# Preparing the experts of a mixture layer in the stage before it

### What is the reference?

```python
# in: x (2, 512, 128); 8 experts, top 2, FFN = 512; rmsnorm(x, w) = x * rsqrt(mean(x*x) + EPS) * w
residual = hidden_states
h = rmsnorm(hidden_states, rms1_w)
h = mamba_block(h, ...)            # a scan over 512 steps, 16 states, 256 channels
h = residual + h                   # h1 in the kernel
residual = h
h = rmsnorm(h, rms2_w)             # hn in the kernel
...
router_logits = hs @ router_w      # moe_block, hs = h as (1024, 128)
rw = jax.nn.softmax(router_logits.astype(jnp.float32), axis=-1)
top_w, sel = jax.lax.top_k(rw, TOP_K)
for e in range(N_EXPERTS):
    w_e = jnp.where(sel == e, top_w, 0.0).sum(axis=-1)
    ye = jax.nn.silu(hs @ Wg[e]) * (hs @ Wu[e]) @ Wd[e]
    out = out + w_e[:, None] * ye
```

### Which lines change?

In Mamba's last items the square, mean and scaling of `hn` for batch 0 are done, and the high and low parts of both experts' weights of turn 0 and of `hn` of batch 0 are made. TensorE runs four idle matmuls before the last projection and three after. MoE begins with the products of batch 0 while batch 1 is normalised. The loads of turn 1's weights stand ahead of the cross attention's loads. The choice is cut into four pieces after tiles 1, 3, 5 and 6, its transposes and copies come later, and passes 0 to 2 of turn 0 are weighed after tiles 13 to 15. GpSimd takes the low parts of hidden tiles 0 to 12 in turn 0. Two of Mamba's buffers move into places of the cross attention.

```diff
 # Mamba, sync:
+        experts.load(sp, d)
 # Mamba, tensor:
+            if i == 28:
+                pe.wait_ge(h1_done.sem, 1)
+                pe.wait_ge(*xsq_done.at(1, 1))
+                mm(ps[:, SPARE, :], C["mean_ones"], xsq[:, 0, :], start=True, stop=True).then_inc(ms_done.sem, 1)
...
-        pe.wait_ge(h1_done.sem, 1)
+        pe.wait_ge(*ln_done.at(1, 1))
+        for _ in range(4):
+            mm(ps[:, C_BANK, :], still[:, 0:P], still[:], start=True, stop=True)
         out_proj(1)
+        for _ in range(3):
+            mm(ps[:, C_BANK, :], still[:, 0:P], still[:], start=True, stop=True)
 # Mamba, scalar:
+            if i == 27:
+                ac.wait_ge(h1_done.sem, 1)
+                A(xsq[:, 0, :], h1[:, 0, :], ACT.Square).then_inc(xsq_done.sem, 1)
+            if i == 30:
+                ac.wait_ge(*ms_done.at(1, 1))
+                A(rn[:, 0, :], ps[:, SPARE, :], ACT.Ln, bias=C["eps"]).then_inc(ln_done.sem, 1)
+                ac.wait_ge(*ln_done.at(1, 1))
+                A(rn[:, 0, :], rn[:, 0, :], ACT.Exp, scale=-0.5).then_inc(r_done.sem, 1)
+        for e in range(2):
+            for k in range(3):
+                ac.wait_ge(weights.loaded[e].sem, 48)
+                A(experts.w_high[:, e, k, :], weights.all[:, e, k, :], ACT.Copy).then_inc(experts.w_high_done.sem, 1)
+        ac.wait_ge(*hn_done.at(1, 1))
+        A(experts.hn_high[:, 0, :], experts.hn[:, 0, :], ACT.Copy).then_inc(experts.hn_high_done.sem, 1)
 # Mamba, vector:
         times_c(ITEMS - 1)
+        dv.wait_ge(experts.loaded.sem, 48)
+        dv.wait_ge(*r_done.at(1, 1))
+        v.scalar_tensor_tensor(experts.hn[:, 0, :], h1[:, 0, :], experts.rms_w[:, 0:1], rn[:, 0, :], ALU.mult, ALU.mult).then_inc(hn_done.sem, 1)
         for k in range(2):
             skip(1, k)
...
+        dv.wait_ge(experts.hn_high_done.sem, 1)
+        v.tensor_tensor(experts.hn_low[:, 0, :], experts.hn[:, 0, :], experts.hn_high[:, 0, :], ALU.subtract).then_inc(experts.hn_low_done.sem, 1)
         residual(1)
 # Mamba, gpsimd, at its end:
+        for e in range(2):
+            for k in range(3):
+                pool.wait_ge(*experts.w_high_done.at(0, 3 * e + k + 1))
+                nc.gpsimd.tensor_tensor(experts.w_low[:, e, k, :], weights.all[:, e, k, :], experts.w_high[:, e, k, :], ALU.subtract).then_inc(experts.w_low_done.sem, 1)
 # MoE, sync:
+        cross.load_line(sp, d)
+        for e in range(2):
+            sp.wait_ge(*w_low_done.at(0, 3 * e + 3))
+            weights.load(sp, d, 1, e)
         cross.load(sp, d)
...
-        with sp.Fori(1, TURNS) as turn:
+        with sp.Fori(2, TURNS) as turn:
 # MoE, tensor, in turn 0 (n is the tile):
+    def bank_of(turn, n):
+        return 4 if is_turn(turn, 0) and n == 2 else 2 * (n % 2)
...
+                    if is_turn(turn, 0) and n == 2:
+                        pe.wait_ge(*hn_done.at(1, 2))
+                        logits(1).then_inc(logit_done.sem, 1)
                     product(ps[:, bank, :], GATE, e, j, hn_high[:, b, :], hn_low[:, b, :], True, True).then_inc(gate_done.sem, 1)
+                    if is_turn(turn, 0) and n == 0:
+                        mean_1()
+                        logits(0)
...
+                    if is_turn(turn, 0) and n == 3:
+                        bias_line()
+                    if is_turn(turn, 0) and n == 7:
                         pe.wait_ge(weight_done.sem, 1)
                         pe.wait_ge(cross.line_copied.sem, 2)
                         for tile in range(8):
...
 # MoE, scalar, before the tiles: square, Ln, Exp, hn_high for batch 1 alone, then
         ac.wait_ge(gate_step.sem, 2)
         A(G[1][:], G[0][:], ACT.Exp).then_inc(gate_step.sem, 1)
...
         nc.scalar.preload_act_table_set("silu_and_others")
 # MoE, vector, in body(turn), after hidden(n); PIECES = (1, 3, 5, 6), POOL_LOW = 12, weighed = n - 13 in turn 0:
+                if hid_done.any(turn, n) and not (is_turn(turn, 0) and n <= POOL_LOW):
...
                     hidden_low(turn, n - 1)
+                if is_turn(turn, 0) and n in PIECES:
+                    next(choice)
+                if weighed(turn, n) in passes(turn):
...
+                    weigh(turn, weighed(turn, n))
 # MoE, gpsimd, in body(turn):
+                if is_turn(turn, 0) and n < POOL_LOW:
+                    hidden_low(turn, n)
```

More of the change, by code:

```diff
@@ L70, in rms_steps, with __init__, sb, flow @@
     return [Flow(ctx.enter_context(nc.semaphore(f"rms_{what}")), 2) for what in ("square", "mean", "ln", "rstd", "scaled")]
-def build_mamba(nc, ctx, x, h1, weights, d, C):
+class ExpertPlaces:
+    def __init__(self, nc, ctx, weights, hn, total, C):
+        def sb(name, shape, dt=F32):
+            return ctx.enter_context(nc.sbuf_tensor("mo_" + name, shape, dt))
+        def flow(name, per=0):
+            return Flow(C["sems"].enter_context(nc.semaphore("mo_" + name)), per)
+        self.weights, self.hn, self.total = weights, hn, total
+        self.rms_w, self.router, self.order = sb("rms_w", [P, 1]), sb("router", [P, EXPERTS]), sb("order", [P, 8, EXPERTS])
+        self.hn_high, self.hn_low = sb("hn_high", [P, 2, SEQ], F32R), sb("hn_low", [P, 2, SEQ], F32R)
+        self.w_high, self.w_low = sb("w_high", [P, 2, 3, 4 * P], F32R), sb("w_low", [P, 2, 3, 4 * P], F32R)
+        self.loaded = flow("loaded")
+        self.hn_high_done, self.hn_low_done = flow("hn_high_done"), flow("hn_low_done")
+        self.w_high_done, self.w_low_done = flow("w_high_done", 6), flow("w_low_done", 6)
+    def load(self, sp, d):
+        for dst, src in ((self.rms_w, "rms2"), (self.router, "router"), (self.order, "order")):
+            sp.dma_start(dst[:], d[src]).then_inc(self.loaded.sem, 16)
+def build_mamba(nc, ctx, x, h1, weights, experts, cross, d, C):
     def sb(name, shape, dt=F32):
@@ L93, in build_mamba @@
     select = sb("select", [P, STATES, P], F32R)
-    b_flat = sb("b_flat", [P, 2, SEQ])
+    b_flat = cross.onehot[:, 0:SEQ], cross.line[:, 0:SEQ]
     xsq = sb("xsq", [P, 2, SEQ])
@@ L111, in build_mamba @@
     hc = sb("hc", [P, 3, 2, SEQ])
-    gated = sb("gated", [P, 2, 2, SEQ])
+    gated = cross.place["bias"][:].rearrange("p (b k) h w -> p b k (h w)", b=2)
     DECAY, SPARE, SUM, C_BANK = (0, 1, 2, 6), 3, 4, 7
@@ L131, in build_mamba @@
     ITEMS = 2 * STATES
-    BY_POOL = range(2, ITEMS - 2, 4)
+    BY_POOL = [2, 6, 10, 14, 18, 22, 26]
     BY_DVE = [i for i in range(ITEMS) if i not in BY_POOL]
@@ L162, in _ @@
                 sp.wait_ge(b_flat_done.sem, b + 1)
-                sp.dma_start(d["states"][b], b_flat[64:64 + 2 * STATES, b, :]).then_inc(b_out.sem, 16)
+                sp.dma_start(d["states"][b], b_flat[b][64:64 + 2 * STATES, :]).then_inc(b_out.sem, 16)
                 sp.wait_ge(b_out.sem, 16 * (b + 1))
@@ L321, in flat @@
         def flat(b, bank):
-            A(b_flat[64:64 + 2 * STATES, b, :], ps[64:64 + 2 * STATES, bank, :], ACT.Copy).then_inc(b_flat_done.sem, 1)
+            A(b_flat[b][64:64 + 2 * STATES, :], ps[64:64 + 2 * STATES, bank, :], ACT.Copy).then_inc(b_flat_done.sem, 1)
         def decay(i):
@@ L570, in load, with build_moe @@
         sp.dma_start(self.all[:, e, DOWN, :].rearrange("p (j d) -> p j d", j=4), expert(d["wd"], turn, e)).then_inc(self.loaded[e].sem, 16)
-def build_moe(nc, ctx, x, h1, x1, weights, cross, d, C):
+def build_moe(nc, ctx, x, h1, x1, weights, experts, cross, d, C):
     def sb(name, shape, dt=F32):
@@ L584, in build_moe @@
     ps = C["psum"]
-    rms_w = sb("rms_w", [P, 1])
-    router = sb("router", [P, EXPERTS])
-    order = sb("order", [P, 8, EXPERTS])
+    rms_w, router, order, hn, total = experts.rms_w, experts.router, experts.order, experts.hn, experts.total
+    hn_high, hn_low, w_high, w_low = experts.hn_high, experts.hn_low, experts.w_high, experts.w_low
     hsq = sb("hsq", [P, 2, SEQ])
     rn = sb("rn", [P, 2, SEQ])
-    hn = sb("hn", [P, 2, SEQ])
     G = [sb(f"gate{i}", [P, 8, EXPERTS]) for i in range(7)]
@@ L608, in build_moe @@
     spread = [flow(f"spread_{i}") for i in range(2)]
-    hn_high_done, hn_low_done = flow("hn_high_done"), flow("hn_low_done")
-    w_high_done, w_low_done = flow("w_high_done", 6), flow("w_low_done", 6)
+    hn_high_done, hn_low_done, w_high_done, w_low_done = experts.hn_high_done, experts.hn_low_done, experts.w_high_done, experts.w_low_done
     gate_done, up_done, silu_done = flow("gate_done", 16), flow("up_done", 16), flow("silu_done", 16)
@@ L634, in split_at @@
     def split_at(turn):
-        steps = {4 + k: (1, k) for k in range(3)}
+        steps = {} if is_turn(turn, 0) else {4 + k: (1, k) for k in range(3)}
         if not is_turn(turn, TURNS - 1):
@@ L639, in split_at, with weighed @@
         return steps
+    MEAN_BANK, LOGITS = 7, 6
+    def bank_of(turn, n):
+        return 4 if is_turn(turn, 0) and n == 2 else 2 * (n % 2)
+    PIECES = (1, 3, 5, 6)
+    def weighed(turn, n):
+        if is_turn(turn, 0):
+            return n - 13 if n >= 13 else None
+        return n // 4 - 1 if n % 4 == 3 else None
```

(122 more changed lines are left out.)

4 lines of the change are left out of this document (removed).

### What did one profiled run look like?

One profiled execution on the slowest core, in us unless ns is written; L12 is line 12 of the kernel. 1 busy time (PEld: TensorE's weight loads), 2 busy tenths in 40 slices (PEclk: granted clock), 3 DMA queues, 4 the chain that ended last, 5 costly groups with the idle time before them and its releaser, 6 DMA issues. The chain is left out here.

```text
span 1205.9 us, 26320 instructions
## 1 busy us (share of the span) xinstructions
PE 1110.2 (92%) x9641; PEld 709.4 (59%) x9641; DVE 935.4 (78%) x1379; ACT 844.9 (70%) x1344; POOL 669.2 (55%) x534
## 2 busy tenths in 40 slices
PE   9878689998767999999999999999999999999976
PEld 3323267876325666666666666667666666667641
DVE  3999687776547888878888787878888788878833
ACT  5655366664545787788877887788868887777844
POOL 1999345443426665756565565746565565646510
PEclk9999989999979999999999999999999999999997
DMA  5332062100204543545344443545334543535310
GB/s 165 105 95 100 18 193 81 35 27 1 105 1 100 144 122 80 129 105 147 86 103 119 127 121 76 131 121 127 92 102 115 138 105 87 135 75 129 87 51 18
DMA packets 81222, 117.46 MB, mean 97 GB/s; under 512 B 26003, under 2 KB 32594, under 8 KB 80714
## 3 DMA queue, kind: packets, MB, share of 16 engines
q1 hardware_dynamic: 80586, 115.03, 36.0%
q10 hardware_dynamic: 512, 0.80, 0.2%
HBM read 41.12 MB, written 0.72 MB: 35 GB/s over the span
## 5 line engine op out<-in xcount | busy, mean ns | idle before, releaser
L1787 POOL TENSOR_TENSOR st_sq_sum<-h 128x512 f32<-128x512 f32 x96 | 122.1, 1272 | 223.1 <-ACT h L1544 222.5
L1791 POOL TENSOR_TENSOR mo_w<-mo_w,x 128x512 f32<-128x512 f32 x96 | 122.7, 1278 | 101.7 <-DVE x L1662 101.6
L1676 DVE SCALAR_TENSOR_TENSOR st_turned<-banks,mo_w 128x1024 f32<-128x1024 f32 x96 | 117.6, 1225 | 70.8 <-ACT banks L1555 37.3
L1544 ACT ACTIVATE h<-banks 128x512 f32<-128x512 f32 x192 | 114.3, 597 | 72.4 <-PE banks L1387 68.3
L1407 PEld LDWEIGHTS banks<-st_wv,stream 128*128 128x128 f32 x768 | 100.7, 191 | 45.1 <-issue 44.4
L1448 PEld LDWEIGHTS banks<-st_p_blocks,st_vs 128*64 128x64 f32 x1536 | 81.2, 137 | 78.1 <-issue 73.9
L1793 POOL TENSOR_TENSOR mo_w<-mo_w,x 128x512 f32<-128x512 f32 x96 | 122.5, 1276 | 0.0
L1576 ACT ACTIVATE st_p_blocks<-banks 64x512 f32<-64x512 f32 x192 | 112.0, 583 | 3.2 <-PE banks L1436 0.8
L1800 POOL TENSOR_TENSOR mo_w<-st_prob,st_ri 128x512 f32<-128x512 f32 x96 | 100.4, 1045 | 15.1 <-DVE st_ri L1762 15.1
L1424 PE MATMUL banks<-st_k_blocks,st_qT 128*32 128x128 f32 x3072 | 103.8, 276 | 5.0 <-DMA st_k_blocks<-st_turned 4.9
L1395 PE MATMUL banks<-st_sq_sum,head_ones 128*128 128x512 f32 x192 | 100.2, 604 | 7.0 <-POOL st_sq_sum L1787 6.9
(11 more groups left out here) (243 smaller groups left out, 2731.5 us busy)
## 6 DMA issues: line engine op xcount, KB each, us to landing
st_qT<-st_turned SPq DMA_DIRECT2D x192, 128.0 KB, 2.3
st_k_blocks<-st_turned SPq DMA_DIRECT2D x384, 64.0 KB, 2.0
st_vs<-st_vn SPq DMA_DIRECT2D x96, 192.0 KB, 2.5
ma_b_rows<-state_rows SPq DMA_DIRECT2D x32, 256.0 KB, 3.6
st_w_raw<-in_w_qk SPq DMA_DIRECT2D x12, 512.0 KB, 4.9
st_vs<-st_vn SPq DMA_DIRECT2D x96, 48.0 KB, 2.1
mo_w_all<-gate_rows SPq DMA_DIRECT2D x1, 3072.0 KB, 12.9
st_wv<-in_w_v SPq DMA_DIRECT2D x12, 256.0 KB, 2.9
```

The source lines that it names most:

```text
L1544: A(sq[:, part, :], ps[:, part, :], ACT.Square).then_inc(sq_done.sem, 1)
L1676: v.scalar_tensor_tensor(turned[:, h % 4], NORM_BANK.unsqueeze(1).to_broadcast([P, 2, SEQ]), 1e12, cos_part[:, which], ALU.min, ALU.mult). ...
L1787: nc.gpsimd.tensor_tensor(sq_sum[:], sq[:, 0, :], sq[:, 1, :], ALU.add).then_inc(sq_summed.sem, 1)
L1791: nc.gpsimd.tensor_tensor(cos_part[:, which, 0, :], cos_part[:, which, 0, :], sin_part[:, 1, :], ALU.subtract).then_inc(add_done.sem, 1)
```

### What were the times without the change?

| | before |
|---|---|
| median of 3 runs | 1207.54 us (1204.22 to 1211.24) |
| the profiled execution, its time | 1207.73 us |
| its span | 1205.9 us |
| TensorE busy | 1110.2 us (92%) |
| VectorE busy | 935.4 us (78%) |
| ScalarE busy | 844.9 us (70%) |
| GpSimd busy | 669.2 us (55%) |
| mean granted TensorE clock | 0.977 of full speed |

### What happened to the run time?

Change in run time: -0.47%.

| | before | after |
|---|---|---|
| median of 20 runs each | 1210.29 us (1204.22 to 1216.3) | 1204.96 us (1202.17 to 1207.99) |
| the profiled execution, its time | 1207.73 us | 1204.46 us |
| its span | 1205.9 us | 1202.7 us |

The ratio is 0.9953, with a 95% interval of 0.9943 to 0.9964: the kernel is faster by 5.3 us between the medians, by 0.47%. The two profiled executions lie 3.2 us apart, so they show less than the medians do. The three runs that the forecast started from had a median of 1207.54 us; with twenty the kernel before stands at 1210.29, 2.75 us higher.

A forecast was written before the change was run, and what follows sets the result against it. The prediction took a chain from Mamba's residual to the first expert products, not one engine, as the bound. Net 9.5 - 1.3 - 1.5 - 0.5 = 6.2 us faster: 1201.3 us, range 1197 to 1206.

The forecast's parts named there:

- a lead of 9.5 us at tile 3: MoE turn 0: fourth tile starts near 155.3 instead of 164.76 us, 9.5 us sooner, with tiles 0 to 2 run meanwhile.
- 3.3 us given back: Losses taken off the 9.5 us at tile 3: 1.3 transposes and bias line, 1.5 TensorE waits, 0.5 Mamba's gating.
- the class within 0.5%: Outcome class for the whole kernel's time: within 0.5%, chance 0.40; faster by over 0.5% had 0.54, slower 0.06.
- the chain between Mamba's residual and the first products: Mamba to MoE: residual at 142.63 us, first product at 156.17; about 11.5 us of batch 1 work remain before tile 3.
- the ScalarE table load of 1.28 us: MoE's start, batch 1, after the residual: a table load at 143.82 us stays in the chain, 1.28 us.
- The mean of one batch: Batch 1's normalisation, after the residual: mean counted at 1.6 us of the about 11.5 us left.
- 0.5 us of delay at Mamba's gating: Mamba's end: the weight split's passes of 1.43 us may delay the gating by 0.5 us.
- GpSimd's passes over the weights: Mamba's last iterations: split passes of 1.43 us each end about 140 us and may delay the gating by 0.5.
- The strongest rival: Turn 0: GpSimd blocks VectorE 1.3 us ten times, losing 8.2 us and 5 more: 1212 us; slower class 0.06.
- transposes and bias line: MoE turn 0: they now run on a full TensorE instead of in idle time, giving back 1.3 us.
- 1.5 for waits: MoE turn 0: with two pairs of banks TensorE waits perhaps 1.5 us.
- the half clock: Kernel before, up to tile 3: TensorE 7.66 of 10 us busy at granted clock 0.71; full at 1.00 from 165.

### Why was the prediction right, and where its terms were not?

The forecast was 6.2 us faster: a lead of 9.5 us at tile 3, the fourth of the sixteen tiles of products in turn 0 (a turn is two experts), less 3.3 us given back. The lead is the time by which the same product starts sooner. Measured were 5.3 us between the medians (ratio 0.9953, 0.9943 to 0.9964). The median, 1204.96 us, lies inside the forecast range of 1197 to 1206, but the kernel before had meanwhile moved up as well, from 1207.54 us in three runs to 1210.29 in twenty. The gain is 0.47%: it fell into the class within 0.5%, which had been given 0.40, and not into the one above it, given 0.54, and the interval reaches into both.

The main cause of the outcome is the one it named: the preparation of the experts left the chain between Mamba's residual and the first products. They start 12.7 us sooner (143.43 instead of 156.17 us) and leave a lead of 4.9 us at the start of the next turn, where TensorE was full before and after. With the split of the weights alone put back behind Mamba's end the kernel took 1214.48 us, 9.2 us more than the changed kernel (both taken by their ratio to the kernel before), and more than the kernel before. Cutting the choice of experts, a chain of small VectorE steps, into pieces is needed as well: with the choice back in one run of steps ahead of the tiles the kernel took 1210.42 us, 5.4 more, though its trace shows only 3.1 of them in MoE. The two losses add up to more than the gain, so they are not shares of it. Three other parts of the change were not taken out one by one: the early normalisation of batch 0, the seven idle matmuls around the last projection, and the earlier loads of turn 1's weights.

- The lead at tile 3 was put at 9.5 us and was 12.5. The forecast kept the ScalarE table load of 1.28 us at MoE's start, which the change takes out: ScalarE's first operation there is the square, at 143.26 us. The mean of one batch took 1.02 us at full clock, not 1.6: that figure came from the kernel before, where four products took 3.27 us while the clock fell from full to half. The forecast also counted 0.5 us of delay at Mamba's gating, and the residual came 0.6 us sooner instead (142.05 against 142.63). That last difference is no finding: in four more executions of kernels with the same instructions on VectorE and TensorE up to there it came between 141.93 and 143.41 us.
- GpSimd's passes over the weights were expected to end about 140 us and to hold Mamba's gating up. They ended at 138.7 (130.82 and 7.88 us), and both gating products took 0.69 us, undisturbed.
- The strongest rival, ten holds of VectorE by GpSimd's low parts of the hidden tiles (tiles 0 to 11, as it turned out in the kernel, not 0 to 12) that cost the whole gain, did not come: TensorE had no wait for a hidden tile of VectorE in turn 0. Four steps of the choice were held, though: they took 1.10 us at 153.48, 1.34 at 156.06, 0.94 at 161.89 and 1.36 at 163.12, against 0.22 to 0.23 undisturbed. The Trainium skill, in "SBUF — State Buffer", section "SBUF: two separate sides", says that GpSimd and a VectorE operation with two SBUF inputs take a shared pair of ports for a whole instruction, and that the other then waits. The trace agrees: under the GpSimd pass that began at 153.21 the reciprocal, with one input, took 0.21 us, and the next step, with two, took 1.10 and ended at 154.58, about when the first of two passes that took 2.52 us together was over. One such hold did cost time, at another place: a low part made by VectorE at 179.53 took 1.52 instead of 0.69 us and delayed the weighing behind it, which TensorE waited for.
- Given back were put at 1.3 us for transposes and bias line, 1.5 for waits and 0.5 for the gating, 3.3 in all. The step that was wrong is here: from tile 3 to the next turn 7.65 us went. The transposes took 0.9, the stretch with the bias line (two small products that prepare the cross attention) 2.3, most of it at half clock, the half clock over tiles 4 and 5 another 2.3, and the wait for the weighing of pass 0, the product of VectorE that frees a buffer for the third down product, 2.0. The change itself places this weighing a tile late. The forecast priced the half clock only as something that the kernel before suffers; the changed kernel has it too, from 153.9 to 160.7 us, and there TensorE is full. At full clock, with the idle stretch ahead of tile 3 filled, bias line and transposes took 1.0 and 0.8 us, still more than 1.3.
- The two errors, 3.0 us too little gained and 4.3 too little lost, cancel for the most part. That the sum came out near the measured gain is largely luck.
- Of the given-back terms, neither of the two that were tried came back as time. Weighed one tile sooner, the wait went, but 1.2 us for GpSimd's low weight parts came in its place, and the kernel took 1205.66 us. With the idle stretch ahead of tile 3 filled with seven unused matmuls the half clock went, but TensorE ran into VectorE (1.22 us) and the clock fell later; 1207.92 us.

### What carries over to other kernels?

A chain at a border between two stages is worth what the fuller engine behind it keeps of it: here 12.5 us of lead became 4.9 within one turn of experts. The engine that is full makes every slow stretch count, and here it was full at half clock for 6.8 us. Follow the starts of the same instruction in two traces to see each loss with its place. Work that once ran in idle time (a small product, a transpose, a slow clock) is paid for as soon as the idle time is gone. A wait that is taken out ahead of a full engine may only uncover the next one: here 1.8 us of waiting for the weighing became 1.2 us of waiting for weights. And compare the profiled execution's mean clock with that of the other runs before reading a late stage: the one of the kernel before (0.977) was well above its usual 0.971.

### What did the runs show of the hardware?

The granted clock can fall behind idle stretches of TensorE as short as 1.8 us: at 153.9 us in the changed kernel, and at 182.8 with the idle stretch ahead of tile 3 filled. That filling made the first of these falls go away. But a fall does not come each time. Behind the wait of 1.83 us that ends at 181.81 the changed kernel kept full clock. Behind the idle stretch of 2.64 us at MoE's end the clock stayed full in the kernel before and with the weight split put back, and fell in the changed kernel and in the three other variants of it (the choice in one run, the weighing one tile sooner, the stretch filled). The stretch is the same work in all of them. The Trainium skill, in "TensorE: Matmul & The Clock Gate", section "Part 1: The HAM clock gate", says of the rise to full clock that its moment varies from run to run with where the first matmuls fall. The runs here show a like thing for the fall. For a forecast this means that the half clock of one execution, which cost 1.5 us at MoE's end and came with 2.1 us in cross attention here, can't be counted as a property of the kernel.

A VectorE step on 128x64 elements with both inputs in SBUF took 0.22 to 0.23 us alone and up to 1.36 us when it met a GpSimd pass over 128x512 elements, which takes 1.28. VectorE products with one input in PSUM were not held: two on 128x512 took 1.28 us together from 154.62, though GpSimd's passes ran until 155.73, and as long as two from 162.44 in the kernel before with no pass beside them.
